# A decoder megakernel: attention values weighed with the values stationary, and the row sums' reciprocals transposed

## What was changed

The weighing swaps its operands: the values of a head (128 x 64) are stationary and the transposed probabilities (128 x 128) move. The result is already transposed, head dimension on partitions; the two heads of a pair go to partitions 0 to 63 and 64 to 127 of one bank, and the heads alternate within each key tile. VectorE's reciprocals of the row sums are spread by GpSimd over 64 columns a head, transposed by TensorE into a second bank, copied out by ScalarE, and multiplied by VectorE with the weighed values into `o_t`. The multiplication of before, the transposes of its result and the copy after them are gone. VectorE scales the keys after the masks of pair 2 instead of ahead of them. GpSimd's `mlp_rstd(l * NB)` moves into the last tile. Declarations of buffers and semaphores are left out.

```diff
+            def spread_sums(n):
+
+                pool.wait_ge(c_rt, n)
+                wait_alone(pool, c_ri, n + 1)
+                pool.tensor_copy(rsum_heads[:, :, :], row_rsum[:, :].unsqueeze(2).to_broadcast([P, HEADS, DH]))\
+                    .then_inc(c_rb, 1)
+
             def rnorm(n, w):
 
                 pool.wait_ge(c_ss, n + 1)
...
                                   l * NB + b + (w + 3) // TT + 1)
                     if w < 2 or nxt:
                         rotate(n0 + w + 2, w % 2)
+                    if w == TT - 1 and not nxt:
+                        mlp_rstd(l * NB)
+                    spread_sums(n0 + w)
+                    if w < 2 or nxt:
                         rnorm(n0 + w + 2, (w + 2) % TT)
                     if w:
                         split_mlp_weights(l, b, w - 1)
...
                 with pool.Fori(0, NB - 1) as b:
                     attention(n0 + b * TT, b, l, True)
                 attention(n0 + (NB - 1) * TT, NB - 1, l, False)
-                mlp_rstd(l * NB)
                 with pool.Fori(0, NB - 1) as b:
                     mlp_rstd(l * NB + b + 1)
                 if l < LAYERS - 1:
...
                 dve.scalar_tensor_tensor(row_bias[:, w % 2, 2 * i:2 * i + 2], row_max[:, w % 2, 2 * i:2 * i + 2],
                                          -1.0, q_rnorm[:, w, 2 * i:2 * i + 2], ALU.mult, ALU.mult).then_inc(c_nb, 1)
 
-            def normalise(n, w):
+            def invert_sums(n, w):
 
                 dve.wait_ge(c_ex, 8 * n + 8)
+                dve.wait_ge(c_rb, n)
                 dve.reciprocal(row_rsum[:, :], row_sum[:, w % 2, :]).then_inc(c_ri, 1)
-                dve.wait_ge(c_ri, n + 1)
+
+            def normalise(n):
+
+                dve.wait_ge(c_rt_out, n + 1)
                 dve.wait_ge(c_pv, 4 * n + 4)
-                dve.tensor_tensor(o_tok[:, :].rearrange("p (h d) -> p h d", d=DH),
-                                  bank[3][:, :].rearrange("p (h d) -> p h d", d=DH),
-                                  row_rsum[:, :].unsqueeze(2).to_broadcast([P, HEADS, DH]), ALU.mult)\
-                    .then_inc(c_on, 1)
-
-            def o_transposed(n):
-
-                dve.wait_ge(c_ot, n + 1)
-                dve.tensor_copy(o_t[:, :, :].rearrange("p c t -> p (c t)"), bank[2][:, :]).then_inc(c_ot_out, 1)
+                if not (isinstance(n, int) and n == 0):
+                    dve.wait_ge(c_wo, n)
+                dve.tensor_tensor(o_t[:, :, :].rearrange("p c t -> p (c t)"), bank[3][:, :], rsum_t[:, :], ALU.mult)\
+                    .then_inc(c_ot_out, 1)
 
             def att_residual(n, tile):
 
...
                     n = n0 + w
                     two, one = (w < 2 or nxt), (w < 3 or nxt)
                     if w:
-                        o_transposed(n - 1)
+                        normalise(n - 1)
                     if not two:
                         if w == 2:
                             mlp_stats(l * NB, 0, 0)
                             mlp_stats(l * NB, 0, 1)
                         else:
                             mlp_aggr(l * NB)
-                    if one:
-                        norm_keys(n + 1, (w + 1) % 2)
                     if two:
                         rope_products(n + 2, (w + 2) % TT, 0)
                     masked(n, w, 2)
+                    if one:
+                        norm_keys(n + 1, (w + 1) % 2)
                     if two:
                         rope_products(n + 2, (w + 2) % TT, 1)
                     if w:
...
                         sum_squares(n + 2)
                     if one:
                         q_odd(n + 1)
-                    normalise(n, w)
+                    invert_sums(n, w)
                     if one:
                         masked(n + 1, (w + 1) % TT, 0)
                         masked(n + 1, (w + 1) % TT, 1)
                     else:
                         input_low(l * NB)
                     if w == TT - 1:
-                        o_transposed(n)
+                        normalise(n)
                         att_residual(n, b * TT + w)
 
             def x_low(n, w, src):
...
                                    bank[4 + i % 2][:, :].rearrange("p (c t) -> p c t", t=P)[:, 0:4:2, :],
                                    ACT.Copy).then_inc(c_pt_out, 1)
 
+            def sums_transposed(n):
+
+                act.wait_ge(c_rt, n + 1)
+                act.wait_ge(c_ot_out, n)
+                act.activation(rsum_t[:, :], bank[2][:, :], ACT.Copy).then_inc(c_rt_out, 1)
+
             def attention(n0, l, nxt):
                 for w in range(TT):
                     n = n0 + w
...
                     probs_transposed(n, w, 3)
                     if one:
                         q_even(n + 1)
-                    else:
+                    sums_transposed(n)
+                    if not one:
                         mlp_input(l * NB, l)
                     if two and w == TT - 1:
                         values(n + 2, (w + 2) % TT)
...
                 pe.wait_ge(c_pt_out, u + 1)
                 if i == 0:
                     pe.wait_ge(c_v, n + 1)
-                    pe.wait_ge(c_on, n)
+                    pe.wait_ge(c_ot_out, n)
                 nk = 2 if w else 1
-                for e in range(2):
-                    h = 2 * i + e
-                    for k in range(nk):
-                        ins = pe.matmul(bank[3][:, h * DH:(h + 1) * DH], probs_t[:, i % 2, 2 * e + k, :],
-                                        v_tok[:, w - nk + 1 + k, h * DH:(h + 1) * DH], start=(k == 0),
-                                        stop=(k == nk - 1))
+                for k in range(nk):
+                    for e in range(2):
+                        h = 2 * i + e
+                        ins = pe.matmul(bank[3][e * DH:(e + 1) * DH, i * P:(i + 1) * P],
+                                        v_tok[:, w - nk + 1 + k, h * DH:(h + 1) * DH], probs_t[:, i % 2, 2 * e + k, :],
+                                        start=(k == 0), stop=(k == nk - 1))
                 ins.then_inc(c_pv, 1)
 
-            def transpose_o(n, free):
+            def transpose_sums(n, free):
 
                 for sem, v in free:
                     pe.wait_ge(sem, v)
-                pe.wait_ge(c_on, n + 1)
-                for c in range(KI):
-                    ins = pe.transpose(bank[2][:, c * P:(c + 1) * P], o_tok[:, c * P:(c + 1) * P], ident[:, :])
-                ins.then_inc(c_ot, 1)
+                pe.wait_ge(c_rb, n + 1)
+                for i in range(KI):
+                    ins = pe.transpose(bank[2][:, i * P:(i + 1) * P],
+                                       rsum_heads[:, 2 * i:2 * i + 2, :].rearrange("p e d -> p (e d)"), ident[:, :])
+                ins.then_inc(c_rt, 1)
 
             def project_o(n):
 
...
                     if one:
                         score(n + 1, (w + 1) % TT, 0)
                         score(n + 1, (w + 1) % TT, 1)
-                    transpose_o(n, free)
+                    transpose_sums(n, free)
                     if w == TT - 1:
                         if two:
                             qkv(n + 2, (w + 2) % TT, 2)
```

More of the change, by code:

```diff
@@ L188, in build @@
         st_att = ExitStack()
-        o_tok = sb("o_tok", [P, INNER], stack=st_att)
+        rsum_heads = sb("rsum_heads", [P, HEADS, DH], stack=st_att)
+        rsum_t = sb("rsum_t", [P, INNER], stack=st_att)
         o_t = sb("o_t", [P, KI, P], stack=st_att)
@@ L220, in build @@
         (c_zero, c_tab, c_xs, c_xt, c_xt_out, c_p, c_sq, c_v, c_ss, c_clip, c_rn, c_rq, c_rope, c_add,
-         c_kn, c_t, c_kt, c_qe, c_qo, c_qk, c_tt, c_nb, c_ex, c_pt, c_pt_out, c_pv, c_ri, c_on, c_ot, c_ot_out,
+         c_kn, c_t, c_kt, c_qe, c_qo, c_qk, c_tt, c_nb, c_ex, c_pt, c_pt_out, c_pv, c_ri, c_rb, c_rt, c_rt_out, c_ot_out,
          c_wo, c_res) = signals(
             "c_zero c_tab c_xs c_xt c_xt_out c_p c_sq c_v c_ss c_clip c_rn c_rq c_rope c_add c_kn c_t "
-            "c_kt c_qe c_qo c_qk c_tt c_nb c_ex c_pt c_pt_out c_pv c_ri c_on c_ot c_ot_out c_wo c_res")
+            "c_kt c_qe c_qo c_qk c_tt c_nb c_ex c_pt c_pt_out c_pv c_ri c_rb c_rt c_rt_out c_ot_out c_wo c_res")
         (d_shift, d_stats, d_aggr, d_eps, d_rstd, d_norm, d_tp, d_tp_out, d_w1, d_gelu, d_act, d_w2, d_res0) = signals(
```

## The computation

```python
def local_attention(q, k, v):
    b, h, n, d = q.shape
    w = n // WINDOW                                   # WINDOW = 128
    bq = q.reshape(b, h, w, WINDOW, d) * QK_SCALE
    ...
    bk, bv = (look_around(bk), look_around(bv))       # the window before, and this one
    sim = jnp.einsum('bhwid,bhwjd->bhwij', bq, bk)
    mask = (i < j) | (i > j + WINDOW) | (j == -1)
    sim = jnp.where(mask, -jnp.finfo(sim.dtype).max, sim)
    attn = jax.nn.softmax(sim, axis=-1)
    out = jnp.einsum('bhwij,bhwjd->bhwid', attn, bv)
    return out.reshape(b, h, n, d)
...
o = o.transpose(0, 2, 1, 3).reshape(b, n, INNER)
x = x + o @ wo
```

## Baseline

| | |
|---|---|
| Time, median of 3 runs | 1212.52 us (1208.71 to 1213.76) |
| Span of the profiled execution | 1215.7 us |
| TensorE busy (matmul) | 1095.3 us, 90% |
| VectorE busy | 760.1 us, 63% |
| ScalarE busy | 545.0 us, 45% |
| GpSimd busy | 364.5 us, 30% |
| TensorE from 550 to 610 us (attention) | 58.05 of 60.00 us, granted clock 1.00 |
| ScalarE, VectorE, GpSimd from 550 to 610 us | 33.32, 41.85, 28.26 us |
| Mean granted TensorE clock | 0.966 of full speed |

### One profiled run, no edit

One profiled execution on the slowest core, in us unless ns is written; L12 is line 12 of the kernel. 1 busy time (PEld: TensorE's weight loads), 2 busy tenths in 40 slices (PEclk: granted clock), 3 DMA queues, 4 the chain that ended last, 5 costly groups with the idle time before them and its releaser, 6 DMA issues.

```text
span 1215.7 us, 18344 instructions
## 1 busy us (share of the span) xinstructions
PE 1095.3 (90%) x5768; PEld 891.3 (73%) x5768; DVE 760.1 (63%) x1886; ACT 545.0 (45%) x1188; POOL 364.5 (30%) x364
## 2 busy tenths in 40 slices
PE   5899799999998898999987699989999898889987
PEld 3677667767686787878876477778878787768776
DVE  7778873666558676667665244666667666644463
ACT  4667423030313565555555233435565555543332
POOL 5212421122124553444440000154435444300020
PEclk9899899999999899999999799999999999999989
DMA  8001020000000000000001000000000000000011
GB/s 303 1 1 52 18 91 1 1 0 0 1 1 19 1 2 18 0 18 0 18 10 53 26 9 9 4 15 2 1 18 0 18 0 26 3 9 9 9 35 35
DMA packets 14330, 25.35 MB, mean 21 GB/s; under 512 B 848, under 2 KB 11208, under 8 KB 13512
## 3 DMA queue, kind: packets, MB, share of 16 engines
q1 hardware_dynamic: 14280, 24.72, 6.2%
HBM read 20.53 MB, written 2.10 MB: 19 GB/s over the span
## 4 chain that ended last, share of the span: by engine, by line
PE 62%; DVE 16%; issue 7%; ACT 6%; DMA 6%; POOL 2%; DVEq 0%; SPq 0%; POOLq 0%; ACTq 0%
PE bank L1433 21%; PE bank L1746 7%; PE bank L1719 7%; DMA shifted<-inner 5%; PE bank L1764 5%; PE bank L1625 5%; PE bank L1577 4%; PE bank L1731 4%; PE bank L1845 3%; DVE conv L585 2%; ACT probs_t L1322 2%; ACT probs L1311 1%; PE bank L1588 1%; DVE scores L897 1%; PE bank L1757 1%
## 5 line engine op out<-in xcount | busy, mean ns | idle before, releaser
L1311 ACT ACTIVATE probs<-scores,row_bias,q_rnorm 128x256 f32<-128x256 f32 (+1 forms) x256 | 144.5, 566 | 161.8 <-DVE row_bias L902 160.8
L1746 PEld LDWEIGHTS bank<-v_tok,probs_t 128*128 128x128 f32 x896 | 114.7, 193 | 50.5 <-ACT probs_t L1322 28.0
L1746 PE MATMUL bank<-v_tok,probs_t 128*128 128x64 f32 x896 | 120.9, 275 | 33.5 <-ACT probs_t L1322 18.6
L1719 PE MATMUL bank<-k_t,q_heads 128*128 128x256 f32 (+1 forms) x512 | 118.0, 364 | 8.4 <-DVE q_heads L886 6.8
L897 DVE CUSTOM_DVE_ANT_0 scores<-bank,mask 128x256 f32<-128x256 f32 (+1 forms) x256 | 89.3, 385 | 26.5 <-PE bank L1719 23.1
L1719 PEld LDWEIGHTS bank<-k_t,q_heads 128*128 128x128 f32 x512 | 87.0, 194 | 17.7 <-issue 8.0
L470 POOL TENSOR_TENSOR norms<-norms,minus_half 128x16 f32<-128x16 f32 x32 | 93.6, 2924 | 2.7
L1433 PE MATMUL bank<-wqkv_hi,x_hi 128*128 128x512 f32 x192 | 89.6, 467 | 1.4 <-ACT v_tok L1288 0.8
L1433 PE MATMUL bank<-t_hi,wm_hi 128*128 128x512 f32 (+1 forms) x192 | 78.2, 407 | 14.1 <-DVE hidden L1055 12.5
L1433 PE MATMUL bank<-wqkv_lo,x_hi 128*128 128x512 f32 x192 | 78.8, 410 | 0.0
L1731 PE MATMUL bank<-ident,probs 128*128 128x128 f32 x448 | 72.8, 280 | 6.2 <-ACT probs L1311 6.2
(11 more groups left out here) (220 smaller groups left out, 2698.2 us busy)
## 6 DMA issues: line engine op xcount, KB each, us to landing
w_stage<-in_wm_l_dram SPq DMA_DIRECT2D x8, 534.0 KB, 3.6
w_stage<-in_wqkv_dram SPq DMA_DIRECT2D x2, 1536.0 KB, 8.0
out_dram<-stream SPq DMA_DIRECT2D x4, 512.0 KB, 2.9
shifted<-inner SPq DMA_DIRECT2D x8, 254.0 KB
stream<-in_x_dram SPq DMA_DIRECT2D x1, 1536.0 KB, 13.2
emb<-in_ctx_dram SPq DMA_DIRECT2D x1, 1536.0 KB, 6.6
inner<-in_w_gate_dram SPq DMA_DIRECT2D x1, 1152.0 KB, 9.3
ew<-in_pos_bias_dram SPq DMA_DIRECT2D x1, 1024.0 KB, 9.8
```

Of the source, the lines that this page charges most:

```text
L1311: act.activation(probs[:, i % 2, e, 0:nk], scores[:, i % 2, e, 0:nk], ACT.Exp, bias=row_bias[:, w % 2, h:h + 1], scale=q_rnorm[:, w, h:h + 1],
L1719: ins = pe.matmul(bank[6 + i % 2][:, e * 2 * P:e * 2 * P + nk], q_heads[:, 2 * i + e, :], k_t[:, i, k0:(w + 1) * P], start=True, stop=True)
L1746: ins = pe.matmul(bank[3][:, h * DH:(h + 1) * DH], probs_t[:, i % 2, 2 * e + k, :], v_tok[:, w - nk + 1 + k, h * DH:(h + 1) * DH], start=( ...
```

## Forecast, written ahead of the run

The prediction took TensorE to bound attention: 1212.5 us less 33 for the weighing plus 21 for ScalarE's copy, about 1201 us. It forecast 1202 us, range 1178 to 1240.

## Measured

The kernel now needs 1.1% more time.

The changed kernel takes 1227.51 us (median of 4 runs, 1220.71 to 1230.03) against 1213.14 us for the kernel before (median of 4): a ratio of 1.0112, 95% interval 1.0077 to 1.0146. It became slower by 14.4 us. The forecast was 1202 us.

The account below looks back on a forecast made before the run.

Parts of the forecast that it names:

- TensorE sets the pace in attention: In attention the chain of waits was taken to run through TensorE almost without a gap.
- The weighing falls from 0.84 to 0.53 us a pair, 33 us in all: TensorE's weighing of a head pair: 30 us off over 24 full tiles, about 3 us for eight first tiles.
- five slots for eight instructions: In a pair's weighing, one head's second instruction overlaps the other's first on separate column halves: 0.53 us, an estimate.
- the price of such a change for the rows of the array: In the MLP, a change of rows in use stretched two TensorE starts from 0.12 to 0.20 and 0.23 us.
- ScalarE's copy delays the exponentials by 0.75 us a tile, 21 us: Copying transposed reciprocals ahead of the next tile's exponentials makes TensorE wait about 0.75 us per tile, over 28 tiles.
- VectorE loses a copy, so it ends no wait: VectorE loses a 0.68 us copy and GpSimd has room, so neither ends a wait; nothing in the sum.
- The strongest way to the other side: TensorE pays for column-form changes: 49 us over 32 tiles, part hidden, ending near 1235 us; slower by over 0.5% had 0.36.

## Afterwards

### Why the prediction missed

The main cause of the 14.4 us is not the weighing but where two small steps stand in the programs of the other engines. With ScalarE's copy of the transposed reciprocals moved behind the next tile's first exponentials the kernel takes 1214.91 us; with VectorE's multiplication moved ahead of the low part of the MLP's input in each layer's last tile it takes 1215.03 us; with both, 1203.75 us, 1.0% faster than the kernel before the change (ratio 0.9904, 0.9883 to 0.9925), all work being done. By the medians each order costs about 12.5 us (by the ratios 12.7 and 10.4 us), and together they turn a gain of 9 to 12 us into a loss of 14. In the last tile of a sequence the copy kept its place in these kernels. The change also moved VectorE's scaling of the keys and GpSimd's `mlp_rstd`; neither move was run by itself, and the kernel that gained 9 to 12 us has both.

Step by step:

- *TensorE sets the pace in attention.* Right for the kernel before. In the changed one it holds in part of a tile only: TensorE now waits 15.3 us for the odd heads' queries, 6.8 us before and 7.8 us in the changed kernel with whole columns, so part of what the weighing saves comes out as idle time. Moving that copy of the queries ahead of the sum of squares on VectorE shortened the way from a tile's last scores to the next tile's first by 0.35 us but delayed the reciprocals, and the kernel took 1227.25 us, no change.
- *The weighing falls from 0.84 to 0.53 us a pair, 33 us in all.* This is the term of the sum that was most mis-sized. The direction was right, the way wrong. It fell to 0.59 us. I had five slots for eight instructions; by their starts they run in four, two at a time, and 109 ns apart from the second pair on. But each change between whole columns and halves costs: a weighing takes 0.59 us where four slots make 0.44, and the transposes behind it 0.59 us where they took 0.45 us. I had the price of such a change for the rows of the array, 0.19 us for one, and set it aside as a rival when it belonged in the sum. Net, a pair gives 0.11 us (1.29 us to 1.18 us), 0.44 us a full tile and not 1.26. Over 24 full tiles that is 10.6 us, not 30. With whole columns in the otherwise unchanged new kernel (one head's result overwrites the other's) the time is 1235.61 us, so the halves give 8 us there.
- *ScalarE's copy delays the exponentials by 0.75 us a tile, 21 us.* The mechanism was right and the place too: from first scores to first transposes of probabilities it went from 3.66 to 4.35 us. The size and the number of tiles were not: TensorE waits 0.53 us, not 0.75, at most of the 24 ends of a sequence's first three tiles, and next to nothing behind the fourth, where more products stand ahead of those transposes (5.3 us or more from the transposed reciprocals to them instead of 2.5 us). The wait for the exponentials grew by 11.9 us in all, and moving the copy away gave 12.6 us. The same copy moved to ScalarE in the kernel before the change, and nothing else, cost 12.0 us.
- *VectorE loses a copy, so it ends no wait.* This is the step that failed outright, a term put at nothing. VectorE's busy time did fall, by 27.4 us, but what counts is what stands ahead of its multiplication. In the last tile of each layer that is the low part of the MLP's input, which waits for ScalarE, which now first copies the reciprocals. TensorE is idle for 4.47 us there, and the MLP begins 10.1 us after the last transposes start, 6.0 us before. The two stretches behind the layers' tiles grew by 10.2 of the profile's 12.3 us. With the multiplication ahead of the low part the MLP begins 5.2 us after those transposes start, and the kernel takes 1215.03 us. I had read one steady tile and multiplied it, and never read the last.
- *The strongest way to the other side*, the changes of form, has half the truth: they are dear, but without them the kernel is slower still.

In us: the weighing's term was about 22 us too large, the copy's about 9 us too large, and the layers' ends, about 10 us, were missing. So the sum came out as a gain where the kernel lost 14.4 us, and the rival that ended slower had another reason for it.

Part of the loss at a layer's end is the clock. In the second layer's end TensorE was granted 0.59 of full speed from 1090 to 1100 us and 0.90 from 1100 to 1110 us, which means stretches at 1.2 GHz; in the kernel before, whose MLP had begun by then, it had 1.00 from 1090 to 1110 us, that is 2.4 GHz. The windows (us, busy times and counts by engine, granted clock, DMA share, GB/s) of the changed kernel:

```profile
1080.00:1090.00 10.00, 6.58 (x47) 4.58 (x45) 3.32 (x15) 3.95 (x9) 1.97 (x3) 0.83 0.03 8
1090.00:1100.00 10.00, 6.35 (x14) 4.62 (x15) 2.32 (x4) 2.65 (x4) 0.00 (x0) 0.59 0.08 18
1100.00:1110.00 10.00, 10.00 (x40) 7.95 (x40) 4.19 (x10) 3.76 (x6) 0.00 (x0) 0.90 0.01 2
```

and with the multiplication moved ahead, where the last transposes start 8.2 us and the projection 11.8 us earlier:

```profile
1080.00:1090.00 10.00, 7.83 (x33) 6.22 (x34) 3.07 (x5) 5.85 (x9) 0.00 (x0) 1.00 0.08 19
1090.00:1100.00 10.00, 9.62 (x42) 7.00 (x41) 5.63 (x14) 3.72 (x6) 0.00 (x0) 1.00 0.03 8
```

The clock was lower after TensorE had waited 1.79 us and then again in and behind the wait of 4.47 us. How much of the 12.5 us is the clock's was not measured by itself. An estimate from the two profiles: with the multiplication moved ahead the two stretches behind the layers' tiles are 13.1 us shorter and TensorE's wait for `o_t` is 6.2 us shorter, which leaves some 7 us that go with the clock, at most. That part varies between executions: with the copy moved and the multiplication left in place the two waits are 4.47 us as well, and yet the stretch behind the second layer is 135.2 us in that profile, where the changed kernel has 140.7 us and the kernel before 134.2 us.

On the column halves the trace and the Trainium skill agree in kind. The section "Key Properties" of the Trainium skill's page "TensorEngine Tiling (Array Packing)" says that a change of tiling mode drains the engine while different tiles work in parallel; here a change costs about 0.15 us on each side of a weighing, and the instructions of a weighing start in pairs 7 ns apart.

### What to carry to other kernels

A step that joins another engine's program delays all that stands behind it there: place it by what the busiest engine needs next, and look at the first and last passes as well as at the steady one, because a short step behind a step that waits is a long one. A faster form of an operation on TensorE has to be priced with its two changes of form; here, where the operations alternate in pieces of about 0.5 us, the two changes took 0.30 of the 0.41 us that a pair would have saved. And idle time ahead of a dense stretch can cost twice, once as a wait and once as a lower clock behind it.

### What the hardware showed that was not expected

- The two column halves seem to run plain float32 matmuls at once without the kernel's alternating them: with all four instructions of one head ahead of the other's four the starts still come in pairs, 13 ns apart instead of 7, and the weighing takes 0.59 us either way. The records do not name the half; that a pair is one instruction of each is inferred from these distances. No run here loads 64 columns without using the two halves, so how much of the gain is the shorter load's stays open.
- Going from whole columns to halves and back costs about 0.15 us each time. Yet going from 128 to 42 stationary columns in the MLP of the kernel before costs nothing to be seen: there, with 512 moving columns, the starts stay 0.23 us apart. Whether the place of the output or the number of columns makes the difference stays open.
- A weighing of 64 moving and 128 stationary columns (0.84 us, the kernel before) was hardly cheaper than one of 128 and 128 (0.89 us, the changed kernel with whole columns).
